# A twelve-head attention block on eight Trainium2 cores: the four key tiles of each weighted sum of V taken in one unit

## The chip, the cores and the metric

One Trainium2 chip (trn2), all 8 cores. Each core works on its own two of the 16 batches and talks to no other. The metric is device microseconds of the slowest core; the kernel before took 162.51 us, the median of 3 runs (161.71 to 163.33).

In the text PE is TensorE, DVE VectorE, ACT ScalarE, POOL GpSimd and SP the queue of SyncE that issues the DMAs.

## What is computed

```
q = (x @ Wq.T), k = (x @ Wk.T), v = (x @ Wv.T + bv)          # (16, 512, 12 heads, 32)
a = einsum('bnhd,bmhd->bhnm', q, k) * 384**-0.5 + adj[:, None]
a = where(all(a == 0, axis=-1), -inf, a)
a = nan_to_num(softmax(a, axis=-1))
o = einsum('bhnm,bmhd->bnhd', a, v).reshape(16, 512, 384)
y = layernorm(x + o @ Wo.T + bo)                             # float32 throughout
```

## The kernel before

A core has B = 2 batches of N = 512 rows and D = 384 columns. The 12 heads lie in G = 3 groups of A = 4 heads, the rows in NT = 4 tiles of 128. The loop has TOTAL = 96 units, one for a batch, group, head and row tile: 16 to a group and batch. Each unit goes through

- PE, score product (L657): one product of 96 stacked rows into a score bank, 128x512;
- DVE, row maximum (L881): adds the adjacency rows, writes p_rows and the negated maximum;
- ACT, exponential (L789): on p_rows in place, with the row sum;
- PE, "turn" (L668, `turn_p`): four 128x128 transposes of p_rows into a turn bank;
- the copy of the turned unit to `pt` (`take_pt`): on DVE (L1025) for units in `VECTOR_UNITS`, on ACT (L837) for the others.

When all 16 units of a group are turned, `weigh_v(i, m)` (L688) multiplies the turned probabilities of sum i by the rows of V, one key tile m at a time: for each of the four heads one product with a stationary of 128x32 that writes 32 rows of `o_bank`; the four tiles accumulate. A float32 product is two instructions in the trace, so one tile shows as 8. There are seven sums: i = 0 to 4 for a whole group (512 columns), i = 5 and 6 for the halves of the last group (256 columns each). `divide_o(i)` on DVE then takes `o_bank` times the reciprocals.

Every engine has its own order, written out by step s (0 to 95). In a step PE issues the score product of unit s+3, then the tiles of the weighted sums that `PV_AT` has for this step, then turn s, then pieces of projections ("chunks": k, q, v, o of three products each, "lin", and "r", the transposes of the reciprocals) by the table `CHUNKS`. DVE issues the row maximum of s+2, reads of finished chunks, `divide_o` where `DIVIDE_AT` says so, and copy s if it is DVE's. ACT issues copy s if it is ACT's, exponential s+2, its reads of chunks (the copy of a k chunk with its row sum, L803 and L806, for one), and the rounding of o. `PV_AT[i][m]` counts steps from 16 i: [18, 18, 20, 20] for i = 0 means tiles 0 and 1 ahead of turn 18 and tiles 2 and 3 ahead of turn 20.

What ties the engines (all by semaphores): score s+3 waits for the row maximum of s, three score banks being used in turn. Turn s waits for exponential s and for the copy of s-2, as there are two turn banks. The row maximum of u waits for turn u-4, as p_rows has four slots. A copy to `pt` from the fourth half group on waits for the weighted sum that read its slot (`pv_done`). The first tile of a weighted sum waits for the last of its 16 copies and for the division of the sum before. `divide_o(i)` waits for the last tile of sum i.

Of the kernel before, what the change touches and what calls it, by code (L numbers as in the profile page):

```python
# [117 lines left out]

PV_AT = [[18, 18, 20, 20], [20, 21, 21, 21], [18, 18, 22, 22], [17, 19, 23, 23], [19, 19, 19, 22], [10, 10, 13, 13]]

VECTOR_READS_AFTER = 1

# [39 lines left out]
def pv_pieces(step):  # L164

    return [(i, m) for i, ats in enumerate(PV_AT) for m, at in enumerate(ats) if UNITS_G * i + at == step]

# [948 lines left out]
```

## Time and profile before

| | |
|---|---|
| median of 3 runs | 162.51 us (161.71 to 163.33) |
| profiled execution, slowest core's time | 161.65 us |
| its span, first to last instruction | 159.8 us (the eight cores 159.1 to 159.8) |
| PE, mean granted clock on this core | 0.994 |
| PE busy | 151.8 us (95%), 1031 products |
| PE weight loads busy | 113.3 us (71%) |
| DVE busy | 128.4 us (80%) |
| ACT busy | 121.0 us (76%) |
| POOL busy | 51.6 us (32%) |

The span is what the trace shows; 1.85 us of the profiled time lie around it. Busy times are those of the slowest core. The end of a PE instruction is a modelled one; its start is recorded. Two products in a row overlap in the timeline, so the distance between starts says what one takes.

### The profile page before, as it was taken

Reading aid. Unit: us, or ns where it says so; the run is one execution under the profiler, and the core shown is the slowest. Engines: PE = TensorE matmul, PEld = TensorE weight load, DVE = VectorE, ACT = ScalarE, POOL = GpSimd, SP = SyncE. Lnnn points to the kernel's source line nnn. Section 1 sums busy time; section 2 is a strip of 40 time slices with the busy share of each in tenths; the row PEclk is TensorE's granted clock in tenths of the full one; section 3 lists DMA queues with packets and bytes.
Section 4 is the critical chain, followed back from the end, with each engine's and each line's share of the span. In section 5 each row is a group of like instructions: output and inputs, shape, how many; then the busy total and the mean of one; then the engine's idle time right before and its main releaser. Section 6 shows DMA issues by size and latency. Waiting matters only on the chain.

```text
span 159.8 us, 3480 instructions; the slowest of 8 cores (159.1 to 159.8 us)
## 1 busy us (share of the span) xinstructions
PE 151.8 (95%) x1031; PEld 113.3 (71%) x1031; DVE 128.4 (80%) x332; ACT 121.0 (76%) x293; POOL 51.6 (32%) x92
## 2 busy tenths in 40 slices
PE   7699999999999999999999999999999999999960
PEld 2287879888558888548885869966598846868750
DVE  0466969988989997558798749998799996998793
ACT  3348679898678999949989968986969967896200
POOL 2002405008895682000412004750004880372212
PEclk9999999999999999999999999999999999999997
DMA  4996999995699008296247900007810111001022
GB/s 140 196 296 211 183 252 260 250 206 152 189 201 201 4 0 184 49 242 166 92 139 180 202 10 0 4 2 164 197 32 4 51 49 53 0 2 49 4 98 98
DMA packets 10674, 19.23 MB, mean 120 GB/s; under 512 B 1696, under 2 KB 4768, under 8 KB 10656
## 3 DMA queue, kind: packets, MB, share of 16 engines
q1 hardware_dynamic: 10656, 19.01, 46.8%
q8 instruction: 9, 0.15, 0.4%
q14 instruction: 9, 0.07, 0.2%
HBM read 8.00 MB, written 1.57 MB: 60 GB/s over the span
## 4 chain that ended last, share of the span: by engine, by line
PE 90%; DMA 3%; ACT 2%; DVE 1%; issue 1%; SPq 1%; POOLq 0%; POOL 0%; ACTq 0%
PE turn_bank L668 29%; PE chunk_bank L537 24%; PE o_bank L688 14%; PE score_bank L657 13%; DMA pt<-w 3%; PE score_bank L537 3%; PE chunk_bank L630 2%; PE turn_bank L569 1%; PE score_bank L637 1%; PE chunk_bank L592 1%; PE chunk_bank L569 1%; PE chunk_bank L602 1%; ACT w_hi L781 1%; POOLq L190 0%; DVE kq_parts L908 0%
## 5 line engine op out<-in xcount | busy, mean ns | idle before, releaser
L789 ACT ACTIVATE p_rows<-p_rows,neg_max 128x512 f32<-128x512 f32 x96 | 68.7, 717 | 8.4 <-DVE neg_max L881 8.0
L881 DVE CUSTOM_DVE_ANT_0 p_rows<-score_bank,adj_rows 128x512 f32<-128x512 f32 x94 | 62.6, 682 | 3.1 <-PE score_bank L657 1.8
L668 PEld LDWEIGHTS turn_bank<-ident,p_rows 128*128 128x128 f32 x384 | 45.4, 141 | 20.0 <-ACT p_rows L789 10.2
L668 PE MATMUL turn_bank<-ident,p_rows 128*128 128x128 f32 x384 | 58.8, 276 | 0.0
L837 ACT ACTIVATE pt<-turn_bank 128x512 f32<-128x512 f32 x52 | 30.7, 591 | 10.4 <-PE turn_bank L668 9.4
L657 PE MATMUL score_bank<-kq_stack 96*128 96x512 f32 x88 | 38.3, 435 | 0.0
L1025 DVE COPY pt<-turn_bank 128x512 f32<-128x512 f32 x44 | 30.2, 686 | 6.9 <-PE turn_bank L668 6.5
L688 PE MATMUL o_bank<-pt,v_rows 128*32 128x512 f32 (+1 forms) x224 | 23.5, 537 | 0.0
L789 ACT ACTIVATION_READ_ACCUMULATOR p_rows<-p_rows,neg_max 128x1 f32 x96 | 18.2, 190 | 0.0
L657 PEld LDWEIGHTS score_bank<-kq_stack 96*128 96x128 f32 x88 | 16.6, 189 | 0.9
L480 POOL TENSOR_TENSOR ot_lo<-o_cols,ot_hi 128x512 fp32r<-128x512 f32 x3 | 3.9, 1295 | 31.6 <-ACT ot_hi L828 31.6
L537 PE MATMUL chunk_bank<-xt_hi,w_hi 128*128 128x512 f32 x30 | 13.7, 455 | 0.0
L688 PEld LDWEIGHTS o_bank<-pt,v_rows 128*32 128x32 f32 x224 | 5.8, 109 | 9.7 <-issue 8.8
L537 PE MATMUL chunk_bank<-xt_hi,w_lo 128*128 128x512 f32 x30 | 11.8, 394 | 0.0
L537 PE MATMUL chunk_bank<-xt_lo,w_hi 128*128 128x512 f32 x30 | 11.7, 392 | 0.0
L480 POOL TENSOR_TENSOR xt_lo<-o_cols,xt_hi 128x512 fp32r<-128x512 f32 (+1 forms) x3 | 3.3, 1103 | 24.5 <-ACT xt_hi L828 24.5
L430 POOL TENSOR_TENSOR w_lo<-pt,w_hi 128x384 fp32r<-128x384 f32 (+1 forms) x3 | 4.7, 1571 | 20.0 <-ACT w_hi L781 20.0
L537 PE MATMUL chunk_bank<-w_hi,xt_hi 128*128 128x384 f32 x24 | 9.9, 413 | 0.0
L537 PE MATMUL chunk_bank<-w_lo,xt_hi 128*128 128x384 f32 x24 | 8.1, 338 | 0.0
L537 PE MATMUL chunk_bank<-w_hi,xt_lo 128*128 128x384 f32 x24 | 8.1, 337 | 0.0
L903 DVE TENSOR_TENSOR kq_parts<-chunk_bank,kq_parts 128x512 fp32r<-128x512 f32 x6 | 4.1, 690 | 4.8 <-ACT kq_parts L803 4.7
L881 DVE DVE_READ_ACCUMULATOR2_ANT neg_max<- 128x1 f32 x96 | 8.0, 83 | 0.0
(113 smaller groups left out, 211.6 us busy)
## 6 DMA issues: line engine op xcount, KB each, us to landing
kq_stack<-kq_parts SPq DMA_DIRECT2D x72, 128.0 KB, 2.5
adj_rows<-adj SPq DMA_DIRECT2D x8, 256.0 KB, 4.7
x_cols<-x_t SPq DMA_DIRECT2D x6, 256.0 KB, 4.4
resid<-x SPq DMA_DIRECT2D x2, 768.0 KB, 5.8
out<-resid SPq DMA_DIRECT2D x8, 192.0 KB, 1.9
pt<-w SPq DMA_DIRECT2D x6, 192.0 KB, 6.9
pt<-w SPq DMA_DIRECT2D x1, 576.0 KB, 9.1
resid<-w SPq DMA_DIRECT2D x1, 576.0 KB, 5.6
```

Source lines behind the costliest of these rows:

```text
L430: nc.gpsimd.tensor_tensor(w_lo[:, w, :, cols], w_raw(i), w_hi[:, w, :, cols].bitcast(F32), ALU.subtract).then_inc(w_lo_by_pool, 1)
L480: nc.gpsimd.tensor_tensor(lo[:, g, cols], o_cols[:, cols], hi[:, g, cols].bitcast(F32), ALU.subtract).then_inc(o_lo_ready, 1)
L537: last = pe.matmul(dst, left[i][:, t, left_cols], right[j][:, t, right_cols], start=(t == 0 and i == j), stop=(t == G - 1 and i == 1))
L569: return pe.matmul(bank[:, :], weight(w)[part][:, t, 0:P], x_part[:, t, :], start=(t == 0 and part == 0 and x_part is xt_hi), stop=(t == G ...
L657: pe.matmul(bank_of(u)[:, :], q_stack[:, slot, a, rows], k_stack[:, slot, a, :], start=True, stop=True).then_inc(scores_done, 1)
L668: last = pe.transpose(turn_bank[u % TURN_BANKS][:, m * P:(m + 1) * P], p_rows[:, u % SLOTS, m * P:(m + 1) * P], ident[:, :])
L688: last = pe.matmul(o_bank[a * HD:(a + 1) * HD, sum_cols(i)], v_rows[:, m, head:head + HD], keys, start=(m == 0), stop=(m == NT - 1), tile_ ...
L789: nc.scalar.activation(p_rows[:, u % SLOTS, :], p_rows[:, u % SLOTS, :], ACT.Exp, bias=neg_max[:, column(u):column(u) + 1], scale=-1.0, ac ...
L837: nc.scalar.activation(pt[:, h % PT_SLOTS, a, :, n2 * P:(n2 + 1) * P], turn_bank[u % TURN_BANKS][:, :].rearrange("p (m n) -> p m n", m=NT) ...
L881: nc.vector.tensor_tensor_reduce(p_rows[:, u % SLOTS, :], bank_of(u)[:, :], adj_rows[:, t, :], -1.0, BIG, ALU.add, ALU.min, neg_max[:, col ...
L903: nc.vector.tensor_tensor(kt_lo[:, slot, :], bank[:, :], kt_hi[:, slot, :].bitcast(F32), ALU.subtract).then_inc(kq_lo_ready, 1)
L1025: nc.vector.tensor_copy(pt[:, h % PT_SLOTS, a, :, n2 * P:(n2 + 1) * P], turn_bank[u % TURN_BANKS][:, :].rearrange("p (m n) -> p m n", m=NT ...
```

## The change

One table is changed. It says at which step, counted from 16 i, PE issues each of the four key tiles of the weighted sums i = 0 to 5.

```diff
-PV_AT = [[18, 18, 20, 20], [20, 21, 21, 21], [18, 18, 22, 22], [17, 19, 23, 23], [19, 19, 19, 22], [10, 10, 13, 13]]
+PV_AT = [[19, 19, 19, 19], [19, 19, 19, 19], [17, 17, 17, 17], [18, 18, 18, 18], [18, 18, 18, 18], [10, 10, 10, 10]]
```

In steps of the loop: the tiles stood ahead of turns 18, 20 (sum 0), 36, 37 (sum 1), 50, 54 (sum 2), 65, 67, 71 (sum 3), 83, 86 (sum 4), 90, 93 (sum 5), in thirteen groups. They now stand ahead of turns 19, 35, 49, 66, 82 and 90, in six groups of four tiles. The number of products is the same, and the orders of DVE, ACT, POOL and SP are the same row for row. The last sum (i = 6) is behind the loop and isn't in the table.

PE's order at sum 1, from score product 38 to turn 37 (`x4` is a turn; the rows on L537 are a k piece, 128x512 and 32x512 the output of a product). Before:

```order
L657 MATMUL score_bank<-kq_stack 128x512
L668 MATMUL turn_bank<-ident,p_rows 128x128 x4
L657 MATMUL score_bank<-kq_stack 128x512
L688 MATMUL o_bank<-pt,v_rows 32x512 x4
L668 MATMUL turn_bank<-ident,p_rows 128x128 x4
L537 MATMUL chunk_bank<-xt_hi,w_hi 128x512
L537 MATMUL chunk_bank<-xt_lo,w_hi 128x512
L537 MATMUL chunk_bank<-xt_hi,w_lo 128x512
L657 MATMUL score_bank<-kq_stack 128x512
L688 MATMUL o_bank<-pt,v_rows 32x512 x12
L668 MATMUL turn_bank<-ident,p_rows 128x128 x4
```

After:

```order
L657 MATMUL score_bank<-kq_stack 128x512
L688 MATMUL o_bank<-pt,v_rows 32x512 x16
L668 MATMUL turn_bank<-ident,p_rows 128x128 x4
L657 MATMUL score_bank<-kq_stack 128x512
L668 MATMUL turn_bank<-ident,p_rows 128x128 x4
L537 MATMUL chunk_bank<-xt_hi,w_hi 128x512
L537 MATMUL chunk_bank<-xt_lo,w_hi 128x512
L537 MATMUL chunk_bank<-xt_hi,w_lo 128x512
L657 MATMUL score_bank<-kq_stack 128x512
L668 MATMUL turn_bank<-ident,p_rows 128x128 x4
```

The 4 and 12 products ahead of turns 36 and 37 have become 16 ahead of turn 35; turns 36 and 37 have only a score product ahead of them.

PE's order at sum 3, from score product 68 to turn 68 and the "r" and "lin" chunks behind it. Before:

```order
L657 MATMUL score_bank<-kq_stack 128x512
L688 MATMUL o_bank<-pt,v_rows 32x512 x4
L668 MATMUL turn_bank<-ident,p_rows 128x128 x4
L657 MATMUL score_bank<-kq_stack 128x512
L668 MATMUL turn_bank<-ident,p_rows 128x128 x4
L657 MATMUL score_bank<-kq_stack 128x512
L688 MATMUL o_bank<-pt,v_rows 32x512 x4
L668 MATMUL turn_bank<-ident,p_rows 128x128 x4
L657 MATMUL score_bank<-kq_stack 128x512
L668 MATMUL turn_bank<-ident,p_rows 128x128 x4
L630 MATMUL chunk_bank<-ident,recip_heads 128x128 x4
L592 MATMUL chunk_bank<-k_sum_heads,kq_parts 128x4 x4
```

After, over the same stretch:

```order
L657 MATMUL score_bank<-kq_stack 128x512
L668 MATMUL turn_bank<-ident,p_rows 128x128 x4
L657 MATMUL score_bank<-kq_stack 128x512
L688 MATMUL o_bank<-pt,v_rows 32x512 x16
L668 MATMUL turn_bank<-ident,p_rows 128x128 x4
L657 MATMUL score_bank<-kq_stack 128x512
L668 MATMUL turn_bank<-ident,p_rows 128x128 x4
L657 MATMUL score_bank<-kq_stack 128x512
L668 MATMUL turn_bank<-ident,p_rows 128x128 x4
L630 MATMUL chunk_bank<-ident,recip_heads 128x128 x4
L592 MATMUL chunk_bank<-k_sum_heads,kq_parts 128x4 x4
```

The two single tiles ahead of turns 65 and 67, and the two tiles ahead of turn 71 (behind these rows), stand together ahead of turn 66.

## Rows read from the trace of the kernel before

**Rows 1.** The page, busy time by engine; then shares of the chain that ended last.

```profile
PE 151.8 (95%) x1031; PEld 113.3 (71%) x1031; DVE 128.4 (80%) x332; ACT 121.0 (76%) x293; POOL 51.6 (32%) x92
...
PE 90%; DMA 3%; ACT 2%; DVE 1%; issue 1%; SPq 1%; POOLq 0%; POOL 0%; ACTq 0%
```

**Rows 2.** Chain of waits in order of time: start us, length us, what.

```profile
63.03 0.44 PE chunk_bank L630 x4
...
64.38 0.44 PE turn_bank L668 x4
...
65.06 0.99 PE o_bank L688 x8
66.05 0.59 PE turn_bank L668 x4
...
67.57 2.71 PE o_bank L688 x24
...
87.41 0.53 PE chunk_bank L537 x3
```

**Rows 3.** Timeline of PE, steps 35 to 39: start us, length us, what [idle before].

```profile
64.22 0.60 PE L668 MATMUL turn_bank<-ident,p_rows 128*128 128x128 f32 x4
...
65.98 0.66 PE L668 MATMUL turn_bank<-ident,p_rows 128*128 128x128 f32 x4
...
70.22 0.66 PE L668 MATMUL turn_bank<-ident,p_rows 128*128 128x128 f32 x4
...
71.64 0.60 PE L668 MATMUL turn_bank<-ident,p_rows 128*128 128x128 f32 x4
71.99 0.48 PE L657 MATMUL score_bank<-kq_stack 96*128 96x512 f32 x1
72.31 0.60 PE L668 MATMUL turn_bank<-ident,p_rows 128*128 128x128 f32 x4
```

**Rows 4.** Timeline of ACT in the same stretch.

```profile
66.68 0.60 ACT L837 ACTIVATE pt<-turn_bank 128x512 f32<-128x512 f32 x1
67.17 0.71 ACT L789 ACTIVATE p_rows<-p_rows,neg_max 128x512 f32<-128x512 f32 x1
...
67.88 0.58 ACT L803 ACTIVATE kq_parts<-chunk_bank 128x512 fp32r<-128x512 f32 x1
...
68.58 0.30 ACT L806 ACTIVATE k_sum_heads<-head_mask,k_sum 128x4 fp32r<-128x4 f32 x1
70.91 0.60 ACT L837 ACTIVATE pt<-turn_bank 128x512 f32<-128x512 f32 x1 [2.03 <-PE turn_bank L668]
71.40 0.71 ACT L789 ACTIVATE p_rows<-p_rows,neg_max 128x512 f32<-128x512 f32 x1
```

**Rows 5.** Timeline of DVE in the same stretch.

```profile
64.90 0.69 DVE L881 CUSTOM_DVE_ANT_0 p_rows<-score_bank,adj_rows 128x512 f32<-128x512 f32 x1
...
65.51 0.69 DVE L881 CUSTOM_DVE_ANT_0 p_rows<-score_bank,adj_rows 128x512 f32<-128x512 f32 x1
...
68.58 0.69 DVE L903 TENSOR_TENSOR kq_parts<-chunk_bank,kq_parts 128x512 fp32r<-128x512 f32 x1 [2.38 <-ACT kq_parts L803]
70.42 0.42 DVE L996 TENSOR_TENSOR o_cols<-o_bank,o_cols 128x256 f32<-128x256 f32 x1 [1.15 <-PE o_bank L688]
```

**Rows 6.** Timelines of PE and DVE around step 17.

```profile
40.43 0.60 PE L668 MATMUL turn_bank<-ident,p_rows 128*128 128x128 f32 x4
...
40.88 0.68 DVE L1025 COPY pt<-turn_bank 128x512 f32<-128x512 f32 x1
41.48 0.68 DVE L881 CUSTOM_DVE_ANT_0 p_rows<-score_bank,adj_rows 128x512 f32<-128x512 f32 x1
```

**Rows 7.** Timelines of PE and ACT around steps 89 to 94.

```profile
139.21 0.66 PE L668 MATMUL turn_bank<-ident,p_rows 128*128 128x128 f32 x4
...
143.78 0.71 ACT L789 ACTIVATE p_rows<-p_rows,neg_max 128x512 f32<-128x512 f32 x1
```

## The prediction

> **What bounds the kernel now.** I read the page's busy times first. TensorE (PE) is busy for 151.8 us of 159.8, VectorE (DVE) for 128.4, which is 1.34 us for each of the 96 loop steps [rows 1]. PE's ends are modelled, so 95% busy doesn't prove that it never waits. The Trainium skill says the same in "Perfetto Trace Analysis", section "Tensor Engine Instruction (MATMUL, LD_WEIGHTS)": the end of a matmul is computed from its size. The chain of waits tells it better: 90% of the span is PE [rows 1], and its pieces follow each other without a gap. A plain step is four transposes of 0.44 us and one score product of 0.24, from 64.38 to 65.06 [rows 2]; the starts of turns 38 and 39 lie 0.67 apart, which I use [rows 3]. Four transposes of reciprocals ("r") add 0.44, a piece of a v or out projection 0.53 [rows 2]. A k or q piece adds 0.70, as the step from 70.22 to 71.64 is 1.42 long and 0.72 of it is the plain step right behind a unit [rows 3]. These pieces end to end fill the loop; so PE bounds, and what it is given or made to wait shows in full at the end.
>
> Then I read how DVE and ACT stand beside it, by the timeline around steps 35 to 39. A step s (turn s = its four transposes) has three followers: the copy of turn s to pt (on DVE or ACT, by VECTOR_UNITS), the row maximum s+2 on DVE and the exponential s+2 on ACT. Turn s+2 needs the copy of s and the exponential of s+2; score s+3 needs maximum s. While PE does weighted sums nothing new comes to them. In the three-tile unit ahead of turn 37 ACT ran dry for 2.03 us and DVE for 2.38, then 1.15 [rows 4, 5]. PE didn't lose by that: exponential 39 ran from 71.40 to 72.11 and turn 39 started at 72.31, on PE's own pace, 0.67 after turn 38 [rows 3, 4]. The reserve left there was at most 0.20 us. This is the row that decides: a block of three tiles just fits.
>
> **The change, part by part.** No product is added or removed; the 24 tiles of the table stay 24. On PE, one tile in a unit takes 0.99 us, three take 2.71, so a tile costs (2.71-0.99)/2 = 0.86 and a unit 0.13 besides; the turn behind it is 0.59 long in place of 0.44 [rows 2]. An entry thus costs 0.13+0.15 = 0.28 us. Thirteen entries become six: 7 x 0.28 = 2.0 us less for PE. By starts the same comes out: 64.22 to 65.98 is 1.76 = 0.67+0.86+0.23, and 0.05 more in the step behind [rows 3].
>
> The row shows a fixed 0.28 for each entry into the 128x32 products. The Trainium skill, "TensorEngine Tiling (Array Packing)", section "Key Properties", states that changing the tiling mode drains TensorE. By that rule alone fewer entries are pure gain, and the result is that of the first rival below.
>
> Against it stands the block: a four-tile unit adds 4 x 0.86 + 0.24 = 3.68 us ahead of one turn. The order of DVE and ACT doesn't change. During the block each finishes what it may (up to maximum s+2 and, if the copy s is not DVE's, s+3) and stops at copy s. Behind it they must serve at their own rates, and PE runs plain steps at 0.67 until its buffered work is gone. The service times are distances between starts: maximum 0.61 (64.90 to 65.51) [rows 5], DVE copy 0.60 (40.88 to 41.48) [rows 6], ACT copy 0.49, exponential 0.71, k copy with its sum 1.00 (67.88 to 68.88), the copy behind a block 0.69 after its turn (70.22, 70.91) [rows 3, 4]. A maximum's result is out 0.69 after its start, an exponential's after 0.71; between them I count 0.03, an estimate near nothing. For the last hop, to PE, I know only an upper bound, 0.20 (72.11 to 72.31), and a lower one, nothing. The sums below have 0.20. The reciprocals' copy on ACT I count like the k copy's first part, 0.58 [rows 4]; "lin" on PE like "r", 0.44. t counts from the start of the turn behind the block.
>
> Sum 1 (i=1, block ahead of turn 35). Turn 35 starts at 64.22+3.68 = 67.90. ACT then has copy 35, exponential 37, copy 36, exponential 38, k, copy 37, exponential 39: t = 0.69+0.49+0.71+0.49+0.71+1.00+0.49+0.71+0.20 = 5.49 for turn 39. PE gets there at 0.72+1.37+1.37+0.67 = 4.13. Wait 1.36, less one entry 0.28: **+1.08**. DVE isn't late here: maximum 38 was made in the block. Before, the divide_o of i=1 held DVE 1.15 us behind the products; that wait goes, but turn 39 does not hang on it.
>
> Sum 0 (block ahead of turn 19, no longer of 18 and 20). Turn 18 loses its cover. Copy 16 ends at 40.88+0.68 = 41.56, so turn 18 starts at 41.76 in place of 40.43+0.67 = 41.10: 0.66. Score 22 waits for maximum 19, seen by PE at 41.48+0.68+0.20 = 42.36, PE being there 0.35 after its turn (71.64, 71.99 [rows 3]), at 42.11: 0.25 [rows 6]. Behind the block DVE has copy 19, maximum 22, copy 20, maximum 23: 0.69+0.60+0.61+0.60+0.69 = 3.19, and exponential 23 lets turn 23 go at 3.19+0.03+0.71+0.20 = 4.13. PE: 0.72+1.11+1.11+0.67 = 3.61. Wait 0.52. Total 1.43-0.28 = **+1.15**.
>
> Sum 2 (ahead of turn 49, all copies on ACT). ACT: five copies (49 to 53), five exponentials (51 to 55), one reciprocal copy: 0.69+2.45+3.55+0.58+0.20 = 7.47 for turn 55. PE: 0.72+5x0.67+4x0.53+0.44 = 6.63. 0.84-0.28 = **+0.56**.
>
> Sum 3 (ahead of turn 66; two entries saved). DVE: copy 66, maximum 69, 0.69+0.60+0.69 = 1.98; from 2.01 ACT: exponential 69, copy 68, exponential 70, reciprocals, copy 69, exponential 71: 0.71+0.49+0.71+0.58+0.49+0.71+0.20 = 3.89, so turn 71 at 5.90. PE: 0.72+0.67+(0.67+0.88)+0.67+0.67 = 4.28, since the two tiles that stood ahead of turn 71 are gone. 1.62-0.56 = **+1.06**.
>
> Sum 4 (ahead of turn 82). DVE: copy 82, maximum 85, copy 83, maximum 86, then exponential 86: 4.13 as in sum 0. PE: 0.72+1.11+0.67+0.67 = 3.17. 0.96-0.28 = **+0.68**.
>
> Sum 5 (half the columns, 0.43 a tile, ahead of turn 90). Turn 90 starts at 139.21+0.67+1.96 = 141.84; copy 90, maximum 93, exponential 93: exponential 94 starts at 141.84+0.69+0.60+0.69+0.03+0.71 = 144.56, against 143.78 before [rows 7]: **+0.78**. The closing sum (i=6) isn't touched.
>
> Together +5.3 us with the last hop at 0.20. It occurs seven times (sums 1 to 4 once each, sum 0 three times); with nothing for it, 7x0.20 = 1.4 less, +3.9. I take the middle, **+4.6**, as neither row is nearer. Each delay stays, since PE has no idle time behind it to give back: between the blocks the pieces are as before. The profiled execution, 161.65 us with its span of 159.8 and 1.85 around it, becomes 166.2. It lies 0.86 below the median of the three runs, 162.51; on that, 167.1. I forecast 167.0.
>
> **Rivals.** (a) The buffers hold (three score banks, p_rows four deep), PE stays fed, and only the entries count: 162.5-2.0 = 160.5. For it: before, no block cost PE a wait, even the three-tile one. Against: its reserve was 0.20 at most and the new block is 0.86+0.28 longer, with a light step right behind. It decides if the reserve behind each block is over 1.4 us. The skill's drain rule above speaks for this one. Chance 0.07. (b) Half the waits: the queues order themselves better than my walk, for instance because maximum s+3 is ready early in sums 1 and 2 and DVE's old waits for o_bank (1.15) vanish. The waits are 4.6+2.0 = 6.6; half, less 2.0, is +1.3: 163.8. Chance 0.13. (c) Nothing moves, waits and entries cancel: 162.5, chance 0.02. (d) PE's waits make its granted clock fall to the lower of its two levels for one block; products take twice as long, 3.7 us more: 170.7. The mean granted clock is 0.994 now (the table of times), but PE has no waits to speak of. Chance 0.04. (e) The forecast with all hops long or a copy late at another place: included in the rest, 0.74, of which the own range is 165.5 to 168.8.
>
> **Numbers.** About 1% (1.6 us) is what a measurement of this kernel can tell from no change. Faster by over 1%: (a), 0.07. Within: (b) and (c), 0.15. Slower: 0.78. The range takes in (b), the bounds +3.9 and +5.3, and the spread of the runs: 163.6 to 169.2. It leaves out (a), (d) and small tails.
>
> **What would show it.** In the profile after: o_bank products in blocks of 32 instructions about 3.5 us long; turns 23, 39, 55, 71 and 86 released by an exponential and starting late, turn 39 some 5.4 us behind turn 35 where PE's own pieces make 4.1; the chain of waits no longer only PE, with ACT and DVE pieces behind each block; DVE's waits for o_bank gone; DVE and ACT idle 2 us or more in each block. It is wrong if the chain stays PE alone (then (a)), or if the steps behind the blocks are 0.67 and the loss sits elsewhere, or if a four-tile block isn't 0.86 a tile.

## The result, and the profile after

The changed kernel takes 169.69 us (median of 4, 169.05 to 170.28), the kernel before in the same runs 162.22 (median of 4). The ratio is 1.0439, with a 95% interval from 1.0385 to 1.0493: slower by about 7.1 us. I had forecast 167.0, with 163.6 to 169.2 as the range. The direction was right, the size too small, and the result lies outside the range. In a few executions of several of these kernels, the kernel before among them, two or more cores of one die had a mean granted clock of 0.82 to 0.86 and the time was 180 to 183 us; they are left out of every time and ratio below.

The slowest core's page, in its parts on the span, the busy times, the granted clock in 40 slices and the chain that ended last:

```profile
span 167.5 us, 3480 instructions; the slowest of 8 cores (165.1 to 167.5 us)
...
PE 154.8 (92%) x1031; PEld 115.1 (69%) x1031; DVE 128.2 (77%) x332; ACT 120.2 (72%) x293; POOL 51.6 (31%) x92
...
PEclk9999999999999999987999999999999999999998
...
PE 73%; ACT 10%; issue 7%; DMA 4%; DVE 3%; SPq 1%; POOLq 0%; POOL 0%; ACTq 0%; DVEq 0%
```

The span is 167.5 us where it was 159.8. PE was 90% of the chain [rows 1] and is 73%; exponentials, copies and the read of the k projection have come into it. The clock row has something that the one before had nowhere inside the loop: an 8 and a 7 in the two slices from 71 to 80 us.

The whole difference can be laid out by place, from the starts of turns in the timelines of the slowest core of each kernel (us). The next to last column is what the prediction summed up.

| sum | from turn to turn | before | after | difference | predicted |
|---|---|---|---|---|---|
| 0 | 16 to 24 | 11.78 | 12.80 | +1.02 | +1.15 |
| 1 | 34 to 40 | 10.14 | 13.57 | **+3.43** | **+1.08** |
| 2 | 48 to 56 | 12.48 | 12.87 | +0.39 | +0.56 |
| 3 | 64 to 73 | 12.29 | 13.27 | +0.98 | +1.06 |
| 4 | 81 to 87 | 9.03 | 9.70 | +0.67 | +0.68 |
| 5 | 89 to the first o product behind turn 94 | 5.98 | 6.70 | +0.72 | +0.78 |
| all | | | | +7.21 | +5.31 |

Another 0.55 us of the 7.7 lies ahead of turn 16, which starts at 39.56 in place of 39.01, where the two kernels are the same; the cores of one execution differ by as much there (38.3 to 39.0 us before, 38.6 to 39.6 after). Five places came out at 3.78 in sum, where 4.23 was summed up. One didn't. Here it is in PE's timeline (start, length, what, idle time before with its releaser; the turns are 35, 37, 38, 39 and 40), the answer to [rows 3]:

```profile
69.43 0.66 PE L668 MATMUL turn_bank<-ident,p_rows 128*128 128x128 f32 x4
...
71.54 0.60 PE L668 MATMUL turn_bank<-ident,p_rows 128*128 128x128 f32 x4
73.97 0.50 PE L537 MATMUL chunk_bank<-xt_hi,w_hi 128*128 128x512 f32 x1 [1.83 <-DVE kq_parts L903]
...
75.51 1.06 PE L668 MATMUL turn_bank<-ident,p_rows 128*128 128x128 f32 x4
...
76.79 1.06 PE L668 MATMUL turn_bank<-ident,p_rows 128*128 128x128 f32 x4
...
78.66 0.60 PE L668 MATMUL turn_bank<-ident,p_rows 128*128 128x128 f32 x4
```

ACT in the same stretch, the answer to [rows 4]: copy 35, exponential 38, the k copy and exponential 39.

```profile
70.13 0.60 ACT L837 ACTIVATE pt<-turn_bank 128x512 f32<-128x512 f32 x1 [3.10 <-PE turn_bank L668]
...
71.81 0.72 ACT L789 ACTIVATE p_rows<-p_rows,neg_max 128x512 f32<-128x512 f32 x1
...
72.51 0.59 ACT L803 ACTIVATE kq_parts<-chunk_bank 128x512 fp32r<-128x512 f32 x1
...
73.91 0.71 ACT L789 ACTIVATE p_rows<-p_rows,neg_max 128x512 f32<-128x512 f32 x1
```

And DVE, the answer to [rows 5]: maximum 39, the read of the k projection (L903) and maximum 40.

```profile
70.50 0.69 DVE L881 CUSTOM_DVE_ANT_0 p_rows<-score_bank,adj_rows 128x512 f32<-128x512 f32 x1 [3.36 <-PE score_bank L657]
...
73.23 0.69 DVE L903 TENSOR_TENSOR kq_parts<-chunk_bank,kq_parts 128x512 fp32r<-128x512 f32 x1 [2.03 <-ACT kq_parts L803]
...
74.50 0.68 DVE L881 CUSTOM_DVE_ANT_0 p_rows<-score_bank,adj_rows 128x512 f32<-128x512 f32 x1
```

PE ran turn 37 at 71.54 and then waited 1.83 us before the first q piece, for DVE's L903. DVE waited for ACT's k copy, which started only at 72.51, behind copy 35, exponential 37, copy 36 and exponential 38. This is the queue on ACT that the prediction walked through. But I let PE run on to turn 39 and wait there; it was caught a turn earlier. In the table `CHUNKS` k(1,1) and q(1,1) have the same chunk bank, so q's first product must wait until DVE has read k. Before, the three-tile unit ahead of turn 37 stood in front of that and covered it.

The second thing is in the lengths. Turn 37 lasts 0.60 us, turns 38 and 39 1.06, and from turn 38 to 39 it is 1.28 where a plain step is 0.67. The granted clock tells why. From 73 to 79 us, busy time of each engine and granted clock (PEclk) on cores 1 and 3 of the same execution:

```profile
core 1: us, PE busy (x) PEld busy (x) DVE busy (x) ACT busy (x) POOL busy (x), PEclk, DMA share, GB/s
73.00:79.00 6.00, 5.03 (x21) 4.17 (x22) 3.87 (x10) 3.61 (x11) 0.00 (x0) 0.72 0.78 198
...
core 3: us, PE busy (x) PEld busy (x) DVE busy (x) ACT busy (x) POOL busy (x), PEclk, DMA share, GB/s
73.00:79.00 6.00, 5.80 (x37) 4.99 (x38) 5.37 (x15) 5.08 (x13) 0.00 (x0) 1.00 0.80 185
```

Core 1 stands at 0.72 in the mean of the stretch, core 3 at 1.00. Read microsecond by microsecond, core 1 has 1.00 up to 74 us, 0.50 from 75 to 77, and 1.00 again from 78 on. Cores 0, 1, 2 and 5 had 0.72, the other four 1.00. All eight had the same idle time, 1.81 to 1.83 us. In the stretch from turn 37 to the next weighted sum core 0 takes 17.61 us (70.85 to 88.46) and core 3 16.00 (70.78 to 86.78): 1.61 us is what the fall from 2.4 to 1.2 GHz cost. The spans part in the same way, 166.8 to 167.5 on the four cores and 165.1 to 165.4 on the others. The time of a run is that of the slowest core, so it has the fall in it if one core has it. The Trainium skill, "TensorE: Matmul & The Clock Gate", section "What's actually happening", says that the array's clock is halved unless the engine has been busy of late; the trace agrees as far as the two levels and the idle stretch ahead of the fall go, but four cores kept the full clock after the same idle time.

Sum 3 is a place that went as predicted. PE: the block, turn 66, and turns 70 and 71, each let go by an exponential.

```profile
112.83 3.64 PE L688 MATMUL o_bank<-pt,v_rows 128*32 128x512 f32 x32
116.40 0.66 PE L668 MATMUL turn_bank<-ident,p_rows 128*128 128x128 f32 x4
...
120.50 0.66 PE L668 MATMUL turn_bank<-ident,p_rows 128*128 128x128 f32 x4 [0.15 <-ACT p_rows L789]
...
122.17 0.66 PE L668 MATMUL turn_bank<-ident,p_rows 128*128 128x128 f32 x4 [0.78 <-ACT p_rows L789]
```

ACT beside it: exponential 69, copy 68, exponential 70, the reciprocals, copy 69, exponential 71.

```profile
118.42 0.72 ACT L789 ACTIVATE p_rows<-p_rows,neg_max 128x512 f32<-128x512 f32 x1 [2.97 <-DVE neg_max L881]
...
119.15 0.58 ACT L837 ACTIVATE pt<-turn_bank 128x512 f32<-128x512 f32 x1
119.64 0.72 ACT L789 ACTIVATE p_rows<-p_rows,neg_max 128x512 f32<-128x512 f32 x1
...
120.36 0.58 ACT L818 ACTIVATE o_cols<-chunk_bank 128x512 f32<-128x512 f32 x1
120.83 0.59 ACT L837 ACTIVATE pt<-turn_bank 128x512 f32<-128x512 f32 x1
121.31 0.72 ACT L789 ACTIVATE p_rows<-p_rows,neg_max 128x512 f32<-128x512 f32 x1
```

The block is 3.64 us long. From turn 66 (116.40) to turn 71 (122.17) it takes 5.77 us; the prediction had 5.90 there and 4.28 for PE alone. The row order on ACT is the one of its sum, and exponential 71 ends at 122.03, 0.14 before the turn: the last hop, for which I had bounds of 0 and 0.20, is 0.14.

The waits, who waited for whom, in total, times and longest:

```profile
ACT p_rows L789 <- DVE neg_max L881: 13.9, 16, 3.0
DVE pt L1025 <- PE turn_bank L668: 13.8, 12, 2.5
ACT pt L837 <- PE turn_bank L668: 13.2, 11, 3.1
...
PE turn_bank L668 <- ACT p_rows L789: 2.5, 7, 0.8
...
PE chunk_bank L537 <- DVE kq_parts L903: 1.8, 1, 1.8
...
PE turn_bank L668 <- DVE pt L1025: 0.4, 1, 0.4
```

The waits of DVE and ACT for turns, 6.5 and 9.4 us before, are what they stood idle in the blocks. The three rows of PE at the end are new. They sum to 4.7 us, less than what the starts tell, since the modelled end of the product ahead covers part of each wait: turn 71 is 1.00 us late by the starts and has 0.78 in its row.

### The profile page after: what moved, and what is told of

It reads as the page before. It is cut to its first block, busy times and chain, and to the rows that moved or that the text cites. A ratio compares the mean times of both kernels' runs of the same rounds, so it can differ in the third digit from the quotient of the medians.

```text
span 167.5 us, 3480 instructions; the slowest of 8 cores (165.1 to 167.5 us)
## 1 busy us (share of the span) xinstructions
PE 154.8 (92%) x1031; PEld 115.1 (69%) x1031; DVE 128.2 (77%) x332; ACT 120.2 (72%) x293; POOL 51.6 (31%) x92
## 4 chain that ended last, share of the span: by engine, by line
PE 73%; ACT 10%; issue 7%; DMA 4%; DVE 3%; SPq 1%; POOLq 0%; POOL 0%; ACTq 0%; DVEq 0%
PE turn_bank L668 22%; PE chunk_bank L537 21%; PE o_bank L688 13%; PE score_bank L657 9%; ACT p_rows L789 5%; DMA x_cols<-x_t 4%; PE score_bank L537 3%; ACT pt L837 2%; ACT kq_parts L803 1%; ACT o_cols L818 1%; PE score_bank L637 1%; PE chunk_bank L569 1%; PE turn_bank L569 1%; PE chunk_bank L602 1%; PE chunk_bank L592 1%
## 5 line engine op out<-in xcount | busy, mean ns | idle before, releaser
L668 PE MATMUL turn_bank<-ident,p_rows 128*128 128x128 f32 x384 | 60.0, 279 | 3.0 <-ACT p_rows L789 2.5
L657 PE MATMUL score_bank<-kq_stack 96*128 96x512 f32 x88 | 38.8, 441 | 0.0
L688 PE MATMUL o_bank<-pt,v_rows 128*32 128x512 f32 (+1 forms) x224 | 22.1, 534 | 0.0
L537 PE MATMUL chunk_bank<-xt_hi,w_hi 128*128 128x512 f32 x30 | 13.8, 461 | 1.8 <-DVE kq_parts L903 1.8
L688 PEld LDWEIGHTS o_bank<-pt,v_rows 128*32 128x32 f32 x224 | 6.6, 109 | 11.6 <-issue 10.6
L537 PE MATMUL chunk_bank<-xt_hi,w_lo 128*128 128x512 f32 x30 | 12.1, 402 | 0.0
L537 PE MATMUL chunk_bank<-xt_lo,w_hi 128*128 128x512 f32 x30 | 11.9, 397 | 0.0
L537 PE MATMUL chunk_bank<-w_hi,xt_hi 128*128 128x384 f32 x24 | 9.9, 414 | 0.0
L537 PE MATMUL chunk_bank<-w_lo,xt_hi 128*128 128x384 f32 x24 | 8.1, 337 | 0.0
L537 PE MATMUL chunk_bank<-w_hi,xt_lo 128*128 128x384 f32 x24 | 8.1, 337 | 0.0
L537 PEld LDWEIGHTS chunk_bank<-xt_hi,w_hi 128*128 128x128 f32 x30 | 5.8, 194 | 2.8 <-DVE kq_parts L903 2.1
```

What stands on the lines that cost most here:

```text
L537: last = pe.matmul(dst, left[i][:, t, left_cols], right[j][:, t, right_cols], start=(t == 0 and i == j), stop=(t == G - 1 and i == 1))
L657: pe.matmul(bank_of(u)[:, :], q_stack[:, slot, a, rows], k_stack[:, slot, a, :], start=True, stop=True).then_inc(scores_done, 1)
L668: last = pe.transpose(turn_bank[u % TURN_BANKS][:, m * P:(m + 1) * P], p_rows[:, u % SLOTS, m * P:(m + 1) * P], ident[:, :])
L688: last = pe.matmul(o_bank[a * HD:(a + 1) * HD, sum_cols(i)], v_rows[:, m, head:head + HD], keys, start=(m == 0), stop=(m == NT - 1), tile_ ...
```

## Experiments

All are given against the kernel before on the same chip. Steps are compared with their own pieces as priced from the trace of before (0.67 a plain step, 0.86 a tile, 0.24 and 0.05 for an entry by starts, the chunks); what is over I call a wait.

**1. One place alone.** `s1_only`, on the kernel before:

```diff
-... [20, 21, 21, 21], ...
+... [19, 19, 19, 19], ...
```

> The kernel before, with only sum 1 moved: its four tiles ahead of turn 35. Theory: in the trace of after this place costs 3.4 us on a core whose TensorE clock falls and 1.8 us on one whose clock holds, in two parts that I had left out or mis-sized. (1) The first q piece behind turn 37 goes to the bank of the k projection and must wait until VectorE has read it (kq_parts, L903), 1.8 us idle. (2) Behind that idle stretch the granted clock falls on some cores, 1.6 us more. Expected 165.4 us, a single PE wait of about 1.8 us for L903, and the other five places as before. Rival A, my prediction's own price (ScalarE's chain alone): +1.1, 163.3. Rival B, the excess of after comes from all six blocks together: no such wait here, under 164.

165.2 us (165.12 to 165.5), the kernel before 162.04; ratio 1.0164, interval 1.0092 to 1.0236, so 1.5 to 3.8 us. The same wait is there, alone:

```profile
72.47 0.50 PE L537 MATMUL chunk_bank<-xt_hi,w_hi 128*128 128x512 f32 x1 [1.83 <-DVE kq_parts L903]
```

Cores 0, 1 and 5 stand at a mean clock of 0.66 to 0.74 from 73 to 78 us and have spans of 162.9 to 163.3; the other five, at 1.00, have 161.0 to 161.8. The place does by itself what it does in the changed kernel, 3.2 us by the medians. Rival A (163.3) lies below the interval, which begins at 163.5, and rival B had no such wait.

**2. The bank.** `q_other_bank`, on the changed kernel:

```diff
-    ((37, 39, 40), 'q', 1, 1, 1),
+    ((37, 39, 40), 'q', 1, 1, 0),
```

> The changed kernel, with the projection q(1,1) in the other chunk bank, whose last reader has long been done; nothing else moves. Theory: the wait for L903 goes, PE reaches turn 38 some 1.8 us sooner, and meets ScalarE's chain at turn 39 instead (exponential 39). That place then costs about the predicted 1.1 us in place of 1.8, and as the wait is shorter and split the granted clock holds on most cores: 169.7 - 0.7 - 1.6 = 167.4 us. Rival: the clock falls whatever the wait, 169.0. Rival: the bank isn't what PE waits for, 169.7.

167.24 and 167.27 us (2 runs); ratio 1.0287, interval 1.0175 to 1.0399. Turns 35, 38 and 39 in PE's timeline:

```profile
69.16 0.66 PE L668 MATMUL turn_bank<-ident,p_rows 128*128 128x128 f32 x4
...
72.65 0.60 PE L668 MATMUL turn_bank<-ident,p_rows 128*128 128x128 f32 x4
...
74.48 0.66 PE L668 MATMUL turn_bank<-ident,p_rows 128*128 128x128 f32 x4 [1.00 <-ACT p_rows L789]
```

The wait for L903 is gone, and turn 39 now waits for exponential 39, as in the prediction. From turn 35 to 39 it is 5.32 us; the sum had 5.49 with the last hop at 0.20, and 5.43 with the measured 0.14. The clock stays at 1.00 on all cores in this stretch. From turn 34 to turn 40 it is 11.10 us, against 10.14 in the kernel before: the place costs 0.96. The predicted chain was there, behind the wait that I had missed. But the same kind of wait came up again: the "lin" chunk of step 42 uses bank 0 too, and now waits there until DVE has read q (L908). Its row at 78.94 has 0.37 us of idle time for that, and turn 43 is 0.63 us later (2.45 behind turn 42, where the changed kernel has 1.82). The new bank gains 0.85 us at turns 34 to 40 and gives 0.63 of it back; most of the 2.4 us that the kernel is faster than the changed one is the clock.

**3. The idle time filled.** `filler`, on the changed kernel, ahead of the first q piece at step 37. The eight products write a bank that is free then, and nothing reads them:

```diff
+                        if (s, kind) == (37, "q"):
+                            bank_free(("r", 1, 0))
+                            for _ in range(8):
+                                pe.matmul(chunk_bank[0][:, :], warm[:, 0:P], warm[:, :], start=True, stop=True)
                         if s == steps[0]:
                             bank_free(before_in_bank(own, n))
```

> The changed kernel, with eight bf16 128x512 products (a result that nobody reads, in the other chunk bank) ahead of the first q piece behind turn 37, to fill PE's 1.8 us of idle time there. The wait for L903 itself stays. Theory: the clock fell because PE stood idle; with the time filled it holds on all cores, and the time falls by the 1.6 us of the slow stretch, to 168.0 us, with turn 38 not earlier than in the changed kernel. Rival: the clock falls for another reason than the idle time, 169.7. Rival: the filler delays PE beyond the wait, over 170.

167.56 us (167.21 to 168.9); ratio 1.0333, interval 1.0237 to 1.043. Turn 35, the filler, the first q product, turns 38 and 39:

```profile
68.92 0.66 PE L668 MATMUL turn_bank<-ident,p_rows 128*128 128x128 f32 x4
...
71.47 1.89 PE L759 MATMUL chunk_bank<-warm 128*128 128x512 bf16 x8
73.46 0.50 PE L537 MATMUL chunk_bank<-xt_hi,w_hi 128*128 128x512 f32 x1
...
74.49 0.60 PE L668 MATMUL turn_bank<-ident,p_rows 128*128 128x128 f32 x4
...
75.16 0.60 PE L668 MATMUL turn_bank<-ident,p_rows 128*128 128x128 f32 x4
```

The first q product starts 4.54 us behind turn 35, in the changed kernel too (69.43, 73.97): the wait itself is untouched. But turn 38 is 0.60 long, turn 39 follows in 0.67, and all eight cores of the profiled run have a granted clock of 1.00 in the stretch. Against the changed kernel's ratio of 1.0439 that is 1.7 us less, the price of the slow stretch. The two intervals touch, so the cores say it better than the times. In the four runs of the changed kernel 16 of 32 core spans are 166.2 us or longer, the others 165.6 or shorter; in the four runs with the filler one of 32 is over 166.0 (167.1, in the run of 168.9, of which no trace was taken). The kernel before has such lone cores too, 5 of 176 in its 22 runs, 1.5 to 2.5 us longer than the middle of the others, at a mean clock of 0.98, and no trace shows where. So at this place it is the idle time that brought the clock down, not the block or the load around it; it needn't be the only thing that can.

**4. The same block elsewhere.** `s1_at37`, on the changed kernel:

```diff
-... [19, 19, 19, 19], [19, 19, 19, 19], ...
+... [19, 19, 19, 19], [21, 21, 21, 21], ...
```

> The changed kernel, with the four tiles of sum 1 ahead of turn 37 in place of 35: still one block of four, but behind turn 36 and the last k piece, so that ScalarE and VectorE have the k reads, an exponential and a copy to do during the block. Theory: the cost of the place is what stands in the queues during the block, not the block's length: both waits (L903, exponential 39) go and the clock holds, 169.7 - 3.4 - 0.3 = 166.0 us. Rival: a block of four costs its wait wherever it stands (before had only three there), 168 to 169.

166.12 us (165.78 to 166.55); ratio 1.0219, interval 1.0145 to 1.0293. Turn 36, the block, turns 37 and 39:

```profile
66.64 0.66 PE L668 MATMUL turn_bank<-ident,p_rows 128*128 128x128 f32 x4 [0.47 <-ACT p_rows L789]
...
68.16 3.64 PE L688 MATMUL o_bank<-pt,v_rows 128*32 128x512 f32 x32
71.73 0.65 PE L668 MATMUL turn_bank<-ident,p_rows 128*128 128x128 f32 x4
...
73.83 0.61 PE L668 MATMUL turn_bank<-ident,p_rows 128*128 128x128 f32 x4
```

Four tiles in one block, 3.64 us long, and behind it no wait: turn 37 to 39 takes 2.10 us, and 0.72+0.70+0.67 make 2.09. A new one of 0.64 us has come ahead of turn 36, where a tile had stood before: with nothing between turns 34, 35 and 36 PE arrives sooner than exponential 36. So a block of four isn't too long in itself. What matters is what stands in the queues of ACT and DVE while it runs, and what hangs on those behind it.

**5. Length against place.** `three_tiles`, on the changed kernel; it leaves out the products of the third key tile of sums 0 to 5:

```diff
-    return [... if UNITS_G * i + at == step]
+    return [... if UNITS_G * i + at == step and m != 2]
```

> The changed kernel with the third key tile of sums 0 to 5 left out (its products are not computed, so its output lacks them): each block has three tiles in place of four, at the same six places; 5 x 0.86 + 0.43 = 4.7 us of PE work are gone. Theory of place: VectorE and ScalarE run dry early in a block (ScalarE stood idle 3.1 us of the 3.7 of sum 1), so what PE waits for behind it does not depend on the block's length but on what the queues still have to do: the waits stay, 1.8 us for L903 and the slow clock behind it too, 169.7 - 4.7 = 165.0 us. Rival, the reason of my prediction (a block of three just fits, the fourth tile makes the waits): the waits shrink by up to 0.86 each and the clock holds: 159.5 to 161.

164.46 us (164.35 to 165.49); ratio 1.0128, interval 1.0069 to 1.0187. The theory of place had 165.0, that of length 159.5 to 161. The first q product behind turn 37, and turns 70 and 71:

```profile
71.67 0.50 PE L537 MATMUL chunk_bank<-xt_hi,w_hi 128*128 128x512 f32 x1 [1.83 <-DVE kq_parts L903]
...
116.51 0.66 PE L668 MATMUL turn_bank<-ident,p_rows 128*128 128x128 f32 x4 [0.15 <-ACT p_rows L789]
...
118.18 0.66 PE L668 MATMUL turn_bank<-ident,p_rows 128*128 128x128 f32 x4 [0.78 <-ACT p_rows L789]
```

These are the waits of the changed kernel, to 0.01 us: 1.83 for L903, 0.15 and 0.78 for the exponentials. By steps, 0.60, 0.46, 1.00, 0.38 and 0.54 us at turns 18, 23, 71, 85 and 86 stand against 0.61, 0.47, 1.00, 0.39 and 0.53. The clock fell here too, on three cores (2, 3 and 7). Taking a quarter out of each block took its own work from the time and nothing else. VectorE and ScalarE are dry long before a block ends, and what they owe behind it is the same. This is shown for three tiles against four at these six places.

**6. Copies moved off ScalarE.** `rebalanced`, on the changed kernel:

```diff
-VECTOR_UNITS = [..., 33, 38, 40, 44, 45, 47, 55, ...]
+VECTOR_UNITS = [..., 33, 36, 38, 40, 44, 45, 47, 50, 52, 55, ...]
```

> The changed kernel with the copies of turns 36, 50 and 52 on VectorE in place of ScalarE (added to VECTOR_UNITS). Theory: behind the blocks of sums 1 and 2 it is ScalarE's chain of copies and exponentials that turns 38, 39 and 55 hang on; each copy taken from it is worth up to 0.49 us there. Sum 1: the k copy is 0.49 earlier, so the wait for L903 falls from 1.8 to about 1.3; sum 2: its 0.7 of waits goes, all but 0.1. Together -1.0: 168.7 us if the clock still falls on some core at the shorter wait, 167.1 if it holds. Rival: VectorE is what limits there too, as it then has the more to do: no change, 169.7, or slower.

166.85 us (166.71 to 167.03); ratio 1.0251, interval 1.0184 to 1.0319. The first q product again:

```profile
73.77 0.50 PE L537 MATMUL chunk_bank<-xt_hi,w_hi 128*128 128x512 f32 x1 [1.33 <-DVE kq_parts L903]
```

The wait has gone from 1.83 to 1.33, the 0.49 of one ScalarE copy. The 0.40 us that turn 55 waited in sum 2 is gone. All eight cores stay at a clock of 1.00 around the wait, and none of the 24 core spans of the three runs is over 165.2 us. With 1.0 us for the copies and 1.6 for the clock the expectation was 167.1. VectorE had room for three more copies here; ScalarE's chain was the one that PE hung on.

**7. The price of an entry.** `spread24`, on the kernel before:

```diff
-PV_AT = [[18, 18, 20, 20], [20, 21, 21, 21], [18, 18, 22, 22], [17, 19, 23, 23], [19, 19, 19, 22], [10, 10, 13, 13]]
+PV_AT = [[18, 19, 20, 21], [19, 20, 21, 22], [18, 19, 20, 22], [17, 19, 22, 23], [18, 19, 20, 22], [10, 11, 12, 13]]
```

> The kernel before with every tile of sums 0 to 5 ahead of another turn: PV_AT = [[18,19,20,21],[19,20,21,22],[18,19,20,22],[17,19,22,23],[18,19,20,22],[10,11,12,13]], 24 groups in place of 13. It prices an entry the other way round. Theory: an entry costs PE 0.28 us wherever it is, so 11 more cost 3.1; small groups leave VectorE and ScalarE supplied, so no new waits: 162.1 + 3.1 = 165.2 us, PE without idle time in the loop. Rival: an entry costs little when PE is fed evenly, and the even supply is worth more: at or under 162. Rival: the entry costs more than 0.28 (a drain that the modelled ends hide): over 166.5.

166.59 us; ratio 1.027, interval 1.0207 to 1.0332, so 3.4 to 5.4 us, more than the expected 3.1. By its time the last rival would have it (an entry dearer than 0.28, over 166.5), so the steps must decide. From turn 16 to turn 90 it takes 105.41 us against 102.02, +3.39. Nine of the eleven entries lie there, 2.6 us at 0.29 by starts; one tile of sum 5 (0.43) has moved out. The rest, 1.2 in balance, is waits, above all at four places (0.45 ahead of turn 38, 0.39 at 40, 0.26 at 43, 0.31 at 50), as tiles that had covered them went elsewhere. 2.6 - 0.4 + 1.2 = 3.4; another 0.87 lies from turn 90 to turn 95, where that tile and the other two entries went (1.0 by their prices). The price of an entry can also be read by itself, where nothing waits: a single tile ahead of turn 18, 19, 20, 35 or 82 makes its step 1.09 to 1.10 us longer, which is 0.86 and the 0.23 to 0.24 of an entry. So the price holds, and that rival falls. "No new waits" was wrong.

**8. The mildest merge.** `mild`, on the kernel before:

```diff
-... [20, 21, 21, 21], ..., [17, 19, 23, 23], ...
+... [21, 21, 21, 21], ..., [18, 18, 23, 23], ...
```

> The kernel before with two entries saved where no queue should run into a wait: sum 1 in one block of four ahead of turn 37 ([21,21,21,21]), sum 3 in two pairs ahead of turns 66 and 71 ([18,18,23,23]). The only version here that may beat the kernel before. Theory: two entries at 0.28, no new wait: 162.1 - 0.6 = 161.5 us. Rival: a wait of 0.5 us for an exponential behind one of the two moves, as behind turn 34 where the first tile of sum 1 stood: 162.1 or a little over.

163.44 us (median of 11), the kernel before 162.50 (of 15); ratio 1.0049, interval 1.0018 to 1.0081: 0.3 to 1.3 us slower. Score product 39 and turn 36:

```profile
65.67 0.48 PE L657 MATMUL score_bank<-kq_stack 96*128 96x512 f32 x1
66.63 0.66 PE L668 MATMUL turn_bank<-ident,p_rows 128*128 128x128 f32 x4 [0.47 <-ACT p_rows L789]
```

Turn 36 waits 0.65 us (by starts) for exponential 36, and turns 68 and 70 wait 0.13 and 0.31. Two entries saved are 0.6, the waits 1.1, and from turn 16 to 90 the trace has +0.62. The rival came nearer, though it had one wait of 0.5. Even the two cheapest merges don't pay, and no version that I ran beats the kernel before.

## Why the prediction was wrong, by its steps

- **PE bounds, and every wait shows at the end.** Right. The places add up to the span's difference, with 0.55 us ahead of turn 16 beside.
- **0.86 us a tile, 0.28 an entry, 2.0 us gained on PE.** Right. The block is 3.64 us long, and `spread24` confirms the entry from the other side. The Trainium skill's rule in "TensorEngine Tiling (Array Packing)", section "Key Properties", that a change of tiling mode drains TensorE, fits a fixed cost for each entry. No run here shows the drain itself, and the cost of an entry is small against a single wait. Rival (a), which it spoke for, is excluded by 9 us.
- **The waits of sums 0, 2, 3, 4 and 5.** Right within 0.2 us each, and a little high throughout, mostly as the last hop is 0.14 and not 0.20.
- **Sum 1, "t = ... 5.49 for turn 39".** This is the step that failed. The walk through ScalarE's queue was right (`q_other_bank` shows 5.32), but PE's own line, "PE gets there at 0.72+1.37+1.37+0.67", took the q piece as free to go. It has a wait of its own: its bank must have been read by VectorE, whose read hangs on ScalarE's k copy. That put the wait ahead of the q piece, with another 0.70 of product work still to come behind it: +1.8 us on a core whose clock holds (10.14 to 11.95 on core 3), not +1.1. I had quoted the k copy in the sum and noticed that maximum 38 was early, and didn't ask who waits for that k copy.
- **The clock, rival (d).** It happened, with a chance of 0.04 given to it. Its price was wrong too: 1.6 us measured, 3.7 said. An unbroken 1.8 us of idle time was not in my working, where the wait was shorter and stood ahead of turn 39. `filler` shows the cause.
- **"A block of three tiles just fits."** The times came out, the reason didn't. The waits behind a block don't depend on its length here (`three_tiles`), and four tiles ahead of turn 37 cost nothing behind them (`s1_at37`). My sums never used the length for the waits, only the order of the queues behind the block, and so were right for another reason than the one I gave.
- **The sum.** 5.3 with the hops at 0.20, 3.9 with none, 4.6 taken; the measured one is 7.1 to 7.2. Of the gap of 2.6, 0.8 is the bank (1.81 against a middle of 0.98 for sum 1), 1.6 the clock, and 0.15 the other five places (3.78 against 3.63).

What stays open: why four cores' clock falls and four keep theirs after the same idle time, what lengthens a lone core of the kernel before now and then, and whether the shorter idle of 1.33 us never brings the clock down or only didn't in these three runs.

## What to carry to other kernels

When you move work on the engine that bounds a kernel, list every semaphore that its next few instructions wait for, banks and buffers among them, and not only the chain that you have in mind; work that stood in front of a wait was its cover. To price a long unbroken block, walk the other engines' queues from its end: they run dry early in it, so what counts is what they owe behind it and who waits for that first, not how long it was. Here an idle stretch of 1.83 us on TensorE cost 1.6 us more by the clock, on some cores only, and that set the time of all. A chunk that is moved to another bank to avoid a wait meets that bank's next user: look it up too (0.63 us in `q_other_bank`).

## What the runs showed of the hardware that was not expected

- An idle stretch of 1.83 us on PE was followed by a granted clock of 0.72 in the mean (73 to 79 us) on four of eight cores and of 1.00 on four, with the same program and idle times of 1.81 to 1.83 us. With 1.33 us idle, and with the stretch filled, all eight stayed at 1.00 in the traced executions. It cost 1.6 us.
- An entry into the 128x32 products costs 0.28 to 0.29 us, the same for groups of one, two, three and four tiles.
- PE can be 0.1 to 0.2 us late with little or no idle time in its rows, as the modelled end of the product ahead covers it: turn 70 is 0.32 us late by the starts, and its row has 0.15.
